# A mixture-of-experts layer on one Trainium2 core: the first product made transposed, with the expert's weights stationary

### Which function is being tuned?

```python
def _L0_ffn_ref(x, gate_w, gate_b, w1, b1, w2, b2):
    ...
    gates = jax.nn.softmax(xt @ gate_w + gate_b, axis=-1)
    expert_idx = jnp.argmax(gates, axis=-1)
    out = jnp.zeros_like(xt)
    for e in range(8):
        h = jax.nn.gelu(xt @ w1[e] + b1[e], approximate=False)   # 192 -> 768
        y = h @ w2[e] + b2[e]                                    # 768 -> 192
        out = jnp.where((expert_idx == e)[:, None], y, out)
    return out.reshape(orig_shape)
...
h = h + _L0_attn_ref(_layernorm(h, axis=-1), ...)
h = h + _L0_ffn_ref(_layernorm(h, axis=-1), ...)
```

### Which lines change?

The operands of the first product change places. The weights of a 128-column block of the expert are now the stationary operand, loaded from an address that depends on the register with the expert's number, and the tile's 128 tokens are the moving one. The result has the hidden dimension on the partitions, in six blocks of 128 tokens, which is the layout that the second product takes. Instead of 12 matmuls of 384 moving columns there are 36 of 128. `make_hidt` and its six f32 transposes are gone; ScalarE makes the high part from the gelu's result in SBUF directly behind the gelu of the same tile, and VectorE makes the low part from the same SBUF tile.

```diff
--- before.py
+++ after.py
@@ -545,8 +545,7 @@
         out_scattered = [sem(f"out_scattered_{par}") for par in range(2)]
         xt_full, hid_full, y_full = sem("xt_full"), sem("hid_full"), sem("y_full")
         xt_high, xt_taken, y_taken = sem("xt_high"), sem("xt_taken"), sem("y_taken")
-        gelu_done, hidt_full, hidt_high, hidt_low, y_added = (sem("gelu_done"), sem("hidt_full"), sem("hidt_high"),
-                                                              sem("hidt_low"), sem("y_added"))
+        gelu_done, hid_high, hid_low, y_added = sem("gelu_done"), sem("hid_high"), sem("hid_low"), sem("y_added")
         N_CONSTS = 29
         N_MOE_CONSTS = 3
         block = ctx.enter_context(nc.Block())
@@ -1104,33 +1103,29 @@
 
                 act.wait_ge(hid_full, j + 1)
                 if not first:
-                    act.wait_ge(hidt_full, j - 1)
-                src = slot(1 + par).rearrange("p (k n) -> p k n", k=2)[:, :, 0:FF // 2]
-                a.activation(hid[par].rearrange("p (k n) -> p k n", k=2), src, ACT.Gelu, scale=1.0 / WSCALE
-                             ).then_inc(gelu_done, 1)
+                    act.wait_ge(hid_low, j - 1)
+                a.activation(hid[par], slot(1 + par)[:, 0:FF], ACT.Gelu, scale=1.0 / WSCALE).then_inc(gelu_done, 1)
 
             def high_hidden(j, par, first=False):
 
-                act.wait_ge(hidt_full, j + 1)
+                act.wait_ge(gelu_done, j + 1)
                 if not first:
                     act.wait_ge(y_full, j - 1)
-                a.activation(hid_parts[par][:, 0, :, :].rearrange("p c t -> p (c t)"), slot(0)[:, 0:FF], ACT.Copy
-                             ).then_inc(hidt_high, 1)
+                a.activation(hid_parts[par][:, 0, :, :].rearrange("p c t -> p (c t)"), hid[par], ACT.Copy
+                             ).then_inc(hid_high, 1)
 
             wait(act, "ps_full", MOE, 0)
-            gelu_hidden(0, 0, first=True)
-            gelu_hidden(1, 1, first=True)
-            high_hidden(0, 0, first=True)
-            gelu_hidden(2, 0)
-            high_hidden(1, 1, first=True)
-            gelu_hidden(3, 1)
-            high_hidden(2, 0)
+            for par in range(2):
+                gelu_hidden(par, par, first=True)
+                high_hidden(par, par, first=True)
+            for par in range(2):
+                gelu_hidden(2 + par, par)
+                high_hidden(2 + par, par)
             with act.Fori(2, SLOT_TILES // 2) as i:
                 for par in range(2):
                     gelu_hidden(i * 2 + par, par)
-                    high_hidden(i * 2 + par - 1, 1 - par)
+                    high_hidden(i * 2 + par, par)
             gelu_hidden(SLOT_TILES - 1, 0)
-            high_hidden(SLOT_TILES - 2, 1)
             high_hidden(SLOT_TILES - 1, 0)
 
 
@@ -1639,9 +1634,9 @@
 
             def low_hidden(j, par):
 
-                dve.wait_ge(hidt_high, j + 1)
-                v.tensor_tensor(hid_parts[par][:, 1, :, :], slot(0)[:, 0:FF].rearrange("p (c t) -> p c t", c=CHUNKS),
-                                hid_parts[par][:, 0, :, :], ALU.subtract).then_inc(hidt_low, 1)
+                dve.wait_ge(hid_high, j + 1)
+                v.tensor_tensor(hid_parts[par][:, 1, :, :], hid[par].rearrange("p (c t) -> p c t", c=CHUNKS),
+                                hid_parts[par][:, 0, :, :], ALU.subtract).then_inc(hid_low, 1)
 
             def take_y(i, par, first=False):
 
@@ -2031,31 +2026,22 @@
                     pe.wait_ge(gelu_done, j - 1)
                 a_both, b_both = (parts[0:rows, bass.ds(e, 1), :].rearrange("p a f -> p (a f)")
                                   for rows, parts in ((HALF + 1, w1a_parts), (HALF, w1b_parts)))
-                for k in range(2):
-                    f = slice(k * FF // 2, (k + 1) * FF // 2)
-                    low = slice(FF + k * FF // 2, FF + (k + 1) * FF // 2)
-                    dst = bank(1 + par, k)[:, 0:FF // 2]
-                    x_a, x_b = x_parts[par][0:HALF + 1, 0, 0, :], x_parts[par][0:HALF, 0, 1, :]
-                    t.matmul(dst, x_a, a_both[:, f], start=True, stop=False)
-                    t.matmul(dst, x_a, a_both[:, low], start=False, stop=False)
-                    t.matmul(dst, x_b, b_both[:, f], start=False, stop=False)
-                    t.matmul(dst, x_b, b_both[:, low], start=False, stop=False)
-                    t.matmul(dst, x_parts[par][0:HALF, 1, 0, :], a_both[0:HALF, f], start=False, stop=False)
-                    last = t.matmul(dst, x_parts[par][0:HALF, 1, 1, :], b_both[:, f], start=False, stop=True)
+                x_a, x_b = x_parts[par][0:HALF + 1, 0, 0, :], x_parts[par][0:HALF, 0, 1, :]
+                low_a, low_b = x_parts[par][0:HALF, 1, 0, :], x_parts[par][0:HALF, 1, 1, :]
+                for c in range(CHUNKS):
+                    f, low = slice(128 * c, 128 * c + 128), slice(FF + 128 * c, FF + 128 * c + 128)
+                    dst = slot(1 + par)[:, f]
+                    t.matmul(dst, a_both[:, f], x_a, start=True, stop=False)
+                    t.matmul(dst, a_both[:, low], x_a, start=False, stop=False)
+                    t.matmul(dst, b_both[:, f], x_b, start=False, stop=False)
+                    t.matmul(dst, b_both[:, low], x_b, start=False, stop=False)
+                    t.matmul(dst, a_both[0:HALF, f], low_a, start=False, stop=False)
+                    last = t.matmul(dst, b_both[:, f], low_b, start=False, stop=True)
                 last.then_inc(hid_full, 1)
 
-            def make_hidt(j, par, first=False):
-
-                pe.wait_ge(gelu_done, j + 1)
-                if not first:
-                    pe.wait_ge(hidt_low, j)
-                for c in range(CHUNKS):
-                    last = t.transpose(slot(0)[:, 128 * c:128 * c + 128], hid[par][:, 128 * c:128 * c + 128], ident[:, :])
-                last.then_inc(hidt_full, 1)
-
             def make_y(e, j, par, first=False):
 
-                pe.wait_ge(hidt_low, j + 1)
+                pe.wait_ge(hid_low, j + 1)
                 if not first:
                     pe.wait_ge(y_taken, j)
                 both = w2_both[:, bass.ds(e, 1), :].rearrange("p a n -> p (a n)")
@@ -2077,7 +2063,6 @@
                 for par in range(2):
                     j = i * 2 + par
                     make_hidden(expert_of(j), j, par)
-                    make_hidt(j - 1, 1 - par)
                     if more or par == 0:
                         make_xt(i + 1, par)
                     make_y(expert_of(j - 2), j - 2, par, first=first_y and par == 0)
@@ -2093,7 +2078,6 @@
             make_hidden(expert_of(0), 0, 0, first=True)
             make_xt(1, 0)
             make_hidden(expert_of(1), 1, 1, first=True)
-            make_hidt(0, 0, first=True)
             make_xt(1, 1)
             two_tiles(1, first_y=True)
             with pe.Fori(2, SLOT_TILES // 2 - 1) as i:
@@ -2101,9 +2085,7 @@
             last = SLOT_TILES // 2
             two_tiles(last - 1, more=False)
             make_hidden(expert_of(last * 2), last * 2, 0)
-            make_hidt(last * 2 - 1, 1)
             make_y(expert_of(last * 2 - 2), last * 2 - 2, 0)
-            make_hidt(last * 2, 0)
             make_y(expert_of(last * 2 - 1), last * 2 - 1, 1)
             make_y(expert_of(last * 2), last * 2, 0)
```

### What did one profiled run look like?

One profiled execution on the slowest core, in us unless ns is written; L12 is line 12 of the kernel. 1 busy time (PEld: TensorE's weight loads), 2 busy tenths in 40 slices (PEclk: granted clock), 3 DMA queues, 4 the chain that ended last, 5 costly groups with the idle time before them and its releaser, 6 DMA issues.

```text
span 1609.8 us, 28304 instructions
## 1 busy us (share of the span) xinstructions
PE 1409.8 (88%) x9687; PEld 967.2 (60%) x9688; DVE 1068.6 (66%) x2491; ACT 778.9 (48%) x1490; POOL 407.7 (25%) x427
## 2 busy tenths in 40 slices
PE   4987799998987799988887799989986899969997
PEld 3443378885433488884343588873433788846665
DVE  5988655657987555568896555659896555664553
ACT  1664356643654456525463556616543666522332
POOL 3000134513000244412000334302000576721222
PEclk7999899997998799998988999988998999979999
DMA  5999022210000122201000223200000543222221
GB/s 136 315 335 291 6 71 71 55 34 31 13 1 0 39 68 51 69 11 42 1 1 1 54 58 75 50 1 30 1 0 1 156 121 86 59 61 55 63 62 31
DMA packets 109549, 104.75 MB, mean 65 GB/s; under 512 B 51772, under 2 KB 99961, under 8 KB 109425
## 3 DMA queue, kind: packets, MB, share of 16 engines
q1 hardware_dynamic: 80210, 54.53, 14.0%
q10 hardware_dynamic: 25744, 39.62, 8.1%
q0 software_dynamic: 3472, 8.97, 1.7%
HBM read 28.78 MB, written 47.40 MB: 47 GB/s over the span
## 4 chain that ended last, share of the span: by engine, by line
PE 47%; DVE 30%; issue 10%; POOL 5%; ACT 5%; DMA 2%; SPq 2%; POOLq 0%; DVEq 0%; ACTq 0%
PE ps L1892 12%; DVE arena L1314 10%; PE ps L1942 7%; PE ps L1872 7%; PE ps L1882 6%; DVE arena L1312 6%; DVE bn L1481 4%; PE ps L1825 4%; PE ps L1986 2%; PE ps L1831 2%; DMA arena<-arena 2%; POOL out L909 1%; SPq L579 1%; ACT arena L1011 1%; ACT arena L963 1%
## 5 line engine op out<-in xcount | busy, mean ns | idle before, releaser
L1942 PE MATMUL ps<-arena,cwt 128*128 128x504 f16 (+2 forms) x1776 | 390.8, 380 | 40.7 <-DVE arena L1312 37.0
L1942 PEld LDWEIGHTS ps<-arena,cwt 128*128 128x128 f16 x1776 | 174.2, 102 | 257.3 <-DVE arena L1312 40.1
L1333 DVE TENSOR_REDUCE nmax<-ps 128x1 f32<-128x128 f32 (+5 forms) x288 | 173.6, 616 | 115.5 <-PE ps L1875 115.5
L1892 PE MATMUL ps<-arena 128*128 128x64 f32 (+2 forms) x2016 | 237.9, 270 | 2.6 <-DVE arena L1341 2.6
L1892 PEld LDWEIGHTS ps<-arena 128*128 128x128 f32 (+2 forms) x2016 | 230.0, 188 | 8.4 <-DVE arena L1341 4.4
L1314 DVE TENSOR_TENSOR arena<-arena 128x1008 f16<-128x1008 f32 (+4 forms) x200 | 227.1, 1135 | 6.9
L989 ACT ACTIVATE arena<-ps,nmax 128x128 f32<-128x128 f32 (+5 forms) x288 | 181.2, 630 | 58.1 <-DVE nmax L1333 55.4
L1341 DVE COPY arena<-ps 128x512 f32<-128x512 f32 (+4 forms) x288 | 152.2, 536 | 70.4 <-PE ps L1882 67.7
L1051 ACT ACTIVATE arena<-ps 128x1008 f32<-128x1008 f32 (+1 forms) x112 | 96.1, 866 | 179.7 <-PE ps L1942 179.7
L1872 PE MATMUL ps<-arena 128*128 128x512 f16 (+6 forms) x780 | 155.1, 311 | 17.9 <-DMA arena<-arena 9.9
L795 POOL TENSOR_TENSOR tmp<-tmp,neg_half 128x1 f32<-128x1 f32 x24 | 13.3, 554 | 546.5 <-DVE tmp L1215 546.5
(11 more groups left out here) (293 smaller groups left out, 2181.5 us busy)
## 6 DMA issues: line engine op xcount, KB each, us to landing
slot_scratch<-empty_slot ACTq DMA_DIRECT2D x1, 38692.5 KB, 130.1
arena<-arena SPq DMA_DIRECT2D x96, 187.5 KB, 2.9
arena<-arena SPq DMA_DIRECT2D x96, 93.8 KB, 2.3
arena<-in_L_ffn_w SPq DMA_DIRECT2D x16, 288.0 KB, 5.9
arena<-in_L_ffn_w SPq DMA_DIRECT2D x8, 576.0 KB, 6.7
arena<-slot_scratch SPq DMA_DIRECT2D x31, 96.5 KB, 1.9
arena<-slot_scratch SPq DMA_DIRECT2D x31, 96.0 KB, 1.9
xa<-in_x POOLq DMA_DIRECT2D x4, 468.8 KB, 4.8
```

The lines of the kernel that those rows point to most:

```text
L1333: v.reduce_max(nmax[0:m, k:k + 1], banks_at(("S", p, k))[0:m, 0:128 * i + m], AX.X, negate=True).then_inc(S["smax_done"], 1)
L1892: last = t.matmul(bank_at(BANKS[job][0])[0:m, 0:DH], probt[(STEPS * p + k) % PROBTS][0:kk, c, 0:m], vt[0:kk, c, DH * hh:DH * hh + DH], sta ...
L1942: last = t.matmul(bank(g, k)[:, 0:c * PITCH].rearrange("p (r c) -> p r c", c=PITCH), cwt[layer][:, w, tap, :], parts[x][:, f:f + 2 * c - 1 ...
```

### How fast was the old version?

| what | value |
| --- | --- |
| time, median of 3 runs | 1608.9 us (1605.02 to 1612.15) |
| the profiled execution: its own time, its span | 1611.56 us, 1609.8 us |
| mean granted TensorE clock over the span | 0.928 |
| TensorE matmul busy, share of the span | 1409.8 us, 88% |
| VectorE, ScalarE, GpSimd busy | 66%, 48%, 25% |
| stretch 1464 to 1500 us: PE, DVE, ACT busy; granted clock | 36.00, 19.04, 10.59 us; 1.00 |
| stretch 1500 to 1550 us: PE, DVE, ACT busy; granted clock | 50.00, 26.79, 16.64 us; 1.00 |
| stretch 1550 to 1600 us: PE, DVE, ACT busy; granted clock | 48.44, 24.74, 15.94 us; 1.00 |

### What was predicted before the run?

The prediction took TensorE to bound the expert loop: 0.66 us of transposes saved less 0.03 us for shorter matmuls gives 0.63 us per tile, times 31 tiles 19.5 us, with about 1 us at the tail; 1589 us, within 1582 to 1622.

### Did it help?

The kernel now needs 2.8% more time.

The changed kernel takes 1657.4 us (median; 1650.9 to 1658.7) against 1610.5 us (1605.0 to 1613.2) for the kernel before on the same chip: a ratio of 1.0282, with a 95% interval of 1.0254 to 1.031. It is 47 us slower, where 1589 us, about 20 us faster, was forecast.

The account below looks back on a forecast made before the run.

Parts of the forecast that it names:

- What bounds the loop: Expert loop: TensorE bounds it, its matmuls busy nearly throughout from 1464 to 1600 us at a granted clock of 1.00.
- The transposes go, 0.66 us per tile: Expert loop: the change removes the six transposes behind the gelu, 0.66 us of a 4.67 us tile.
- no wait for ScalarE or VectorE would set the pace: Expert loop: a 4.0 us step still holds 1.6 us of ScalarE and 2.6 us of VectorE, so no new wait.
- 36 short matmuls cost 2.00 us: Hidden product: 36 matmuls of 128 columns at the V product's 56 ns take 2.00 us, 0.03 us more than now.
- A register address is free: Weight loads in the expert loop: one from a register address takes 91 ns against 90 ns at a fixed address.
- The way to the other side: Hidden product: 36 register-addressed loads issue more slowly; break-even 73 ns per matmul, 1639 us at 100 ns; slower had chance 0.17.
- the forecast step of 4.0 us: Expert loop: the time of one step after the change, against 4.67 us per tile before.
- The size of the gain without the addresses: Expert loop: forecast gain of 0.63 us per tile, times 31 tiles, 19.5 us.

### Why was the prediction wrong?

**The cause.** The change made the kernel 47 us slower because TensorE's sequencer, not its array, sets the pace of the expert loop afterwards. Per tile the first product needs 24 different addresses worked out from the register with the expert's number, where it needed 8; each is an instruction of 46 ns on the sequencer in the profile, and a block of six matmuls with four new addresses takes 0.52 us (3.13 us / 6), where it takes 0.35 us with fixed ones (2.08 us / 6). The 12 matmuls of 384 columns before started 0.16 us apart (1.97 us / 12), which left room for their 8 addresses; the 36 of 128 columns need only 0.06 us each, against roughly 0.12 us for a new address. With the weights at a fixed address, and all else of the change kept, the kernel took 1600.1 us against 1611.7 us before. With all 36 loads still from the register but only 4 different addresses it took 1604.9 us. With all 36 from the register and 12 different addresses it took 1611.1 us, and with the 24 addresses on the moving operand, the tokens being stationary, 1655.2 us. On average over the loop, a tile takes 4.11, 4.31, 4.53 and 5.92 us in these, and 5.91 us in the changed kernel.

**What bounds the loop.** Right for the kernel before: the loop there was bound by TensorE's matmuls. The prediction took for granted that the same resource would still bind afterwards; that did not hold.

**The transposes go, 0.66 us per tile.** Right. They are gone, and nothing on ScalarE or VectorE took their place: with the fixed address a tile takes 0.44 us less than before, with the new hand-over in place. That no wait for ScalarE or VectorE would set the pace was right too.

**36 short matmuls cost 2.00 us.** This is the step that failed. The price of 56 ns per matmul came from the attention's V product, which has the same shape but fixed addresses. For fixed addresses it holds: 2.08 us for the 36, 58 ns each, in the run with the fixed address. In the changed kernel they took 3.13 us. The Trainium skill, TensorE: Matmul & The Clock Gate, section "Wait — 56ns, not 53.3ns?", has 55 to 56 ns between warm matmuls of 128 columns; the 56 ns of the V product agree. The Trainium skill, TensorE: Matmul & The Clock Gate, section "Back-to-back issue gap", has about 81 ns for pairs of load and matmul at 128 columns. The runs here differ, and they decide: such pairs stood 56 and 58 ns apart wherever their addresses were not new.

**A register address is free.** The reason given for using that price was one load per tile from a register address, of 91 ns against 90 ns from a fixed one. Two things were wrong with it. The duration of a load says nothing of what the sequencer does before it. And one new address between long matmuls is hidden by what is queued, while 24 in a row are not: in the run with 12 instead of 24 addresses each one less was worth 0.115 us, from 12 to 4 only 0.03 us. The rows to look at were in the trace of before already: 62 FUSED_REGOPS on each of four lines of the first product, 8 per tile, one for each different address.

**The way to the other side.** It was named, with 0.17 for slower, but the range ended below it: loads whose addresses are worked out are issued more slowly, 1639 us at 100 ns per matmul. The measured mean is 3.13 us / 36 = 87 ns, and yet the time is 18 us above that figure. What was left out is the sequencer's other work. For each product it reads an expert's number into a register; for the second product this is a load of 304 ns and register arithmetic of 151 ns. Before, it did this in the middle of the first product, hidden behind matmuls. Now it gets to it at the end of the first product, and TensorE stands idle for 0.59 us ahead of a second product that was not touched. In every second tile, where the loop turns, it stands idle for another 0.33 us or so. Against the forecast step of 4.0 us the tiles take 6.02 and 6.34 us in turn: 1.13 us more in the first product, 0.75 us more from the first token transpose to the second product (0.97 us, against 0.22 us with the fixed address), and on average 0.2 us more at the end of the tile.

**The size of the gain without the addresses.** Even with a fixed address the gain is 11.6 us by the medians, not 19.5 us. A tile takes on average 0.44 us less than before, not 0.63 us: the product needs 2.08 us, not 2.00, and in every second tile, where the loop turns, TensorE waits for the sequencer even so. Such a tile takes 4.27 to 4.46 us in the middle of the loop, the others 4.12 us, which makes 0.11 us on average; before, all took 4.67 us.

### What carries over to other kernels?

Before cutting a matmul with run-time addresses into smaller pieces, count the different addresses per step, not the columns: here each one over what the queue hid cost 0.115 us, twice the 56 ns of the 128-column matmul that it belonged to. A duration of an instruction is no price for issuing it; take the price of a stream from the distance of starts in a stream with the same kind of address, and look at the sequencer's own records on the lines to be multiplied, and at what else it does in a step, such as reading registers and branching. Where the same address can serve more than one matmul in a step, its repeats are free.

### What did the runs show of the hardware that was not expected?

- Reuse of an address that has been worked out costs nothing that can be seen: 36 loads from the register with 4 different addresses run 0.06 us apart, all but the first four, and the kernel is 5 us from the one with fixed addresses.
- The cost of an address is the same on the stationary and on the moving operand: 5.91 and 5.92 us per tile.
- A slow issue is paid for later too. In the changed kernel the idle time of 0.59 us stands ahead of a product whose code was not changed, and the timeline calls it "issue". The view of the line that reads the expert's number shows the sequencer at work in it: a register load of 304 ns that started at 1548.4 us, and arithmetic of 151 ns, which before ran in the middle of the first product.
